# Reordering the last window row of a two-stage attention kernel: where the next image's statistics, logits and output projection stand

**Profiler page.** How to read it: one execution, slowest core, us unless ns; L and a number is a source line. 1 busy time by engine, 2 the same in 40 slices (tenths; PEclk the granted TensorE clock), 3 DMA queues, 4 the chain that set the end, 5 groups by cost and what they waited for, 6 DMA issues and landing times.

```text
span 3588.2 us, 105422 instructions
## 1 busy us (share of the span) xinstructions
PE 3314.2 (92%) x39908; PEld 1988.2 (55%) x39908; DVE 2758.4 (77%) x4577; ACT 1826.5 (51%) x3490; POOL 2297.9 (64%) x1889
## 2 busy tenths in 40 slices
PE   6999989899898998989989899999999999999998
PEld 3356654566445664456643666346663466634666
DVE  4968869688696886968769687786877868788786
ACT  3445644466444664356543565435654355543565
POOL 2857747677385774767647676576765667556774
PEclk7999989999899998999989999999999999999999
DMA  4632327322372223712247122561225612265132
GB/s 103 137 88 67 86 67 145 76 64 83 79 139 67 84 78 79 141 50 86 78 84 139 50 83 76 107 131 54 79 61 115 123 57 85 58 123 115 50 86 63
DMA packets 204335, 317.44 MB, mean 88 GB/s; under 512 B 16922, under 2 KB 176154, under 8 KB 203802
## 3 DMA queue, kind: packets, MB, share of 16 engines
q0 software_dynamic: 31936, 148.66, 21.3%
q1 hardware_dynamic: 171866, 161.61, 15.8%
HBM read 45.97 MB, written 38.54 MB: 24 GB/s over the span
## 4 chain that ended last, share of the span: by engine, by line
PE 34%; issue 25%; POOL 25%; DVE 6%; DMA 5%; ACT 3%; POOLq 1%; DVEq 0%; ACTq 0%; SPq 0%
POOL sp__70 L1801 9%; POOL sp__70 L1794 8%; DMA prod<-prod 5%; PE P L488 4%; DVE prod L1424 3%; POOL xw L1780 3%; POOL xr L1787 2%; PE P L733 2%; PE P L360 2%; PE P L493 2%; PE P L720 1%; PE P L390 1%; PE P L506 1%; PE P L654 1%; PE P L393 1%
## 5 line engine op out<-in xcount | busy, mean ns | idle before, releaser
L1801 POOL TENSOR_TENSOR sp__70<-sp__70,rc 128x588 f32<-128x588 f32 x512 | 599.9, 1172 | 517.0 <-DVE rc L1553 504.1
L1424 DVE TENSOR_TENSOR prod<-P,vpad 128x896 f32<-128x896 f32 (+1 forms) x768 | 790.1, 1049 | 140.8 <-PE P L488 127.3
L1794 POOL TENSOR_TENSOR sp__70<-sp__70,mx 128x588 f32<-128x588 f32 x512 | 600.2, 1172 | 193.0 <-DVE mx L1543 192.7
L1117 ACT ACTIVATE sp__70<-sp__70 128x588 f32<-128x588 f32 x512 | 356.3, 697 | 555.6 <-POOL sp__70 L1794 555.3
L1550 DVE TENSOR_REDUCE sm<-sp__70 128x12 f32<-128x588 f32 x512 | 389.3, 760 | 292.4 <-ACT sp__70 L1117 292.3
L1536 DVE TENSOR_TENSOR sp__70<-P,relb 128x588 f32<-128x588 f32 x512 | 388.2, 760 | 153.1 <-PE P L720 144.5
L488 PE MATMUL P<-at,sel 108*128 108x448 bf16 x1512 | 429.0, 363 | 64.5 <-DVE prod L1424 32.4
L1714 POOL DMA_DIRECT2D prod<-prod x216 | 202.3, 939 | 368.5 <-DVE prod L1424 364.3
L1543 DVE TENSOR_REDUCE mx<-sp__70 128x12 f32<-128x588 f32 x512 | 389.3, 760 | 9.0
L733 PE MATMUL P<-ident,sp__70 113*98 113x113 f32 x3072 | 366.6, 272 | 16.1 <-DVE sp__70 L1536 16.1
L733 PEld LDWEIGHTS P<-ident,sp__70 113*98 113x98 f32 x3072 | 336.8, 135 | 73.6 <-issue 49.9
(11 more groups left out here) (258 smaller groups left out, 7182.2 us busy)
## 6 DMA issues: line engine op xcount, KB each, us to landing
prod<-prod POOLq DMA_DIRECT2D x216, 672.0 KB, 5.4
vbd<-vs SPq DMA_DIRECT2D x512, 147.0 KB
xin<-in_x SPq DMA_DIRECT2D x126, 336.0 KB, 5.2
out<-ot SPq DMA_DIRECT2D x184, 168.0 KB, 4.2
out<-ot SPq DMA_DIRECT2D x80, 84.0 KB
wn<-in_L_conv_qkv_weight SPq DMA_DIRECT2D x2, 432.0 KB, 6.3
wno<-in_L_conv_proj_weight SPq DMA_DIRECT2D x2, 144.0 KB, 6.7
self<-in_sel SPq DMA_DIRECT2D x3, 91.1 KB
```

Of the source, the lines that this page charges most:

```text
L1117: go(sp_[:, b, :], sp_[:, b, :], ACT.Exp).then_inc(p_exp, 1)
L1424: tt(by_row(dst), by_row(P[:, b:b + len(op), 0:CT]), val, ALU.mult).then_inc(prod_ok, 1)
L1794: tt(per_head(sp_[:, b, :]), per_head(sp_[:, b, :]), spread(mx[:, b, :]), ALU.subtract).then_inc(t_sub, 1)
L1801: tt(per_head(sp_[:, b, :]), per_head(sp_[:, b, :]), spread(rc[:, b, :]), ALU.mult).then_inc(p_norm, 1)
```

**Old kernel.**

| what | value |
|---|---|
| median of 3 runs | 3595.31 us |
| profiled execution, its time | 3590.0 us |
| profiled execution, its span | 3588.2 us |
| mean granted TensorE clock | 0.951 of full |
| TensorE (PE) busy | 3314.2 us, 92% |
| VectorE (DVE) busy | 2758.4 us, 77% |
| GpSimd (POOL) busy | 2297.9 us, 64% |
| ScalarE (ACT) busy | 1826.5 us, 51% |

**Computes.**

```python
x = x + outlook(gn(x))    # 3x3 neighbourhood attention; weights = softmax(gn(x) @ W_attn + b_attn)
x = x + windows(gn(x))    # shifted 7x7 windows, 12 heads

def gn(v, G=32):          # statistics over the whole image, per group of 6 channels
    m, s = mean(v), var(v)
    return (v - m) / sqrt(s + eps)

def windows(x):           # per window of 49 tokens and per head
    q, k, v = split(x @ qkv_weight.T + qkv_bias)
    p = softmax(q * hd ** -0.5 @ k.T + rpb + mask)
    return (p @ v) @ proj_weight.T + proj_bias
```

**Modification.** TensorE's last row, until now the common row loop with two hooks, is written out. The next images' last chunk is measured ahead of the sums of the second pair, and `aggregate` follows at once; `group_variances` stands behind `turn_probs(w, 1)`, ahead of the fourth scores. The output projection of row `w - 1` is split: two of its three tiles stand ahead of the logits, the third behind the third pair's transposes, and the matmuls of half contraction that stood side by side are in different parts. GpSimd makes the four maximum subtractions of the last two pairs first and their four normalizations afterwards. ScalarE loads the square root's table earlier, and the exponentials of the third pair follow the first normalized tile. VectorE moves the biases and maxima of the fourth pair around `coefficients`, and the sums of the third behind them.

```diff
--- before.py
+++ after.py
@@ TensorE @@
-                def between_last(p): ...
-                def after_last(p): ...
+                def last_row():
+                    n, src, y = RT, yt[:, (w - 1) % 2, :, :], wot
+                    turn_probs(w, 0)
+                    pe.wait_ge(x_kept, ONE + T * CHUNKS * (i + 2))
+                    turn_out(w - 2, 1, R1)
+                    scores(w, 2)
+                    attend(w, 0)
+                    turn_out(w - 2, 2, R2)
+                    pe.wait_ge(ot_kept, ONE + NT * (R - 2) + 2)
+                    turn_out(w - 2, 3, R1)
+                    group_means(2 * i + 2, R0)
+                    turn_probs(w, 1)
+                    group_variances(2 * i + 2, R0)
+                    scores(w, 3)
+                    attend(w, 1)
+                    pe.wait_ge(ot_kept, ONE + NT * (R - 1))
+                    mm(P[LO, R2, 0:n], y[:, 0, 128:192], src[:, 0], start=True, stop=False)
+                    mm(P[HI, R2, 0:n], y[:, 2, 0:64], src[:, 2], start=True, stop=False)
+                    mm(P[:, R1, 0:n], y[LO, 1, 0:128], src[LO, 1], start=True, stop=False)
+                    mm(P[:, R1, 0:n], y[:, 0, 0:128], src[:, 0], start=False, stop=True).then_inc(out_mm, 1)
+                    mm(P[:, R2, 0:n], mid[:, 2, :], src[:, 1], start=False, stop=True).then_inc(out_mm, 1)
+                    pe.wait_ge(g_std, ONE + 2 * i + 3)
+                    logits(Gn, NEXT_BANK)
+                    turn_logits(Gn, NEXT_BANK)
+                    turn_probs(w, 2)
+                    pe.wait_ge(fin_ok, ONE + T * (R - 1) + 1)
+                    mm(P[:, R1, 0:n], y[HI, 1, 64:192], src[HI, 1], start=True, stop=False)
+                    mm(P[:, R1, 0:n], y[:, 2, 64:192], src[:, 2], start=False, stop=True).then_inc(out_mm, 1)
+                    attend(w, 2)
+                    turn_out(w - 1, 0, R2)
+                    turn_probs(w, 3)
+                    turn_out(w - 1, 1, R1)
+                    attend(w, 3)
...
@@ ScalarE, last_row @@
+                    keep_probs(w, 0, 0)
                     exp_step(w, 1, 0)
-                    keep_probs(w, 0, 0)
...
-                    exp_step(w, 2, 0)
+                    load_table(4 * i + 4, ACT.Sqrt)
 
                     keep_probs(w, 1, 0)
                     keep_probs(w, 1, 1)
-                    exp_step(w, 2, 1)
-                    load_table(4 * i + 4, ACT.Sqrt)
                     deviation(2 * i + 2, R0)
                     load_table(4 * i + 5, ACT.Exp)
...
                     normalize(Gn, 0, (0,))
+                    exp_step(w, 2, 0)
+                    exp_step(w, 2, 1)
+                    keep_logits(Gn, NEXT_BANK)
                     exp_step(w, 3, 0)
                     exp_step(w, 3, 1)
...
@@ VectorE, last_row @@
                     stat_x(i + 1, w - 2, (2,))
-                    stat_x(i + 1, w - 1, (0,))
+                    stat_x(i + 1, w - 1, range(T))
+                    aggregate(2 * i + 2, x_stat, T * CHUNKS * (i + 2))
                     prob_sum(w, 1, 0)
-                    stat_x(i + 1, w - 1, (1,))
                     prob_sum(w, 1, 1)
                     score_bias(w, 2, 0)
                     score_bias(w, 2, 1)
+                    deviate(2 * i + 2, R0)
                     score_max(w, 2, 0)
-                    stat_x(i + 1, w - 1, (2,))
                     score_max(w, 2, 1)
                     keep_y(w, 0)
-                    aggregate(2 * i + 2, x_stat, T * CHUNKS * (i + 2))
-                    prob_sum(w, 2, 0)
-                    deviate(2 * i + 2, R0)
-                    prob_sum(w, 2, 1)
-                    ahead(w, 1)
+                    score_bias(w, 3, 0)
                     coefficients(2 * i + 2)
...
+                    score_max(w, 3, 0)
+                    score_bias(w, 3, 1)
+                    score_max(w, 3, 1)
+                    keep_y(w, 1)
+                    prob_sum(w, 2, 0)
+                    prob_sum(w, 2, 1)
                     finish(w - 1, 0, R1)
                     finish(w - 1, 1, R2)
-                    finish(w - 1, 2, R0)
-                    wrap_out(w - 1)
-                    prob_sum(w, 3, 0)
-                    prob_sum(w, 3, 1)
-                    keep_y(w, 2)
                     soft_max(Gn, NEXT_BANK)
                     soft_shift(Gn, NEXT_BANK)
+                    prob_sum(w, 3, 0)
+                    finish(w - 1, 2, R1)
+                    prob_sum(w, 3, 1)
+                    wrap_out(w - 1)
+                    keep_y(w, 2)
                     keep_y(w, 3)
...
@@ GpSimd @@
-                for w in range(NW):
+                for w in range(NW - 1):
                     window_row(w)
+                shift_step(NW - 1, 1, 0)
+                shift_step(NW - 1, 1, 1)
+                normalize_step(NW - 1, 1, 0)
+                normalize_step(NW - 1, 1, 1)
+                for p in (2, 3):
+                    shift_step(NW - 1, p, 0)
+                    shift_step(NW - 1, p, 1)
+                for p in (2, 3):
+                    normalize_step(NW - 1, p, 0)
+                    normalize_step(NW - 1, p, 1)
```

More of the change, by code:

```diff
@@ L858, in after @@
                         turn_next(NW - 1, 2, R1)
-                def between_last(p):
+                def last_row():
                     w, Gn = NW - 1, CHUNKS * (i + 1)
                     R = NW * i + w
[L864 to L889, removed]
+                    n, src, y = RT, yt[:, (w - 1) % 2, :, :], wot
@@ L893, in window_row @@
                         turn_probs(w, p)
[L894 to L902, removed]
+                        between(w, p)
+                        scores(*pair_after(w, p, AHEAD))
+                        y_bank_free(w, p)
                         attend(w, p)
[L904 to L907, removed]
+                        after(w, p)
                 first_keys((0, 1), EDGE)
@@ L922, in _ @@
                 window_values(0, 1)
-                for w in range(NW):
+                for w in range(NW - 1):
                     window_row(w)
+                last_row()
                 w, Gn = NW - 1, CHUNKS * (i + 1)
@@ L930, in _ @@
                 pe.wait_ge(ot_kept, ONE + NT * (R - 1) + 2)
-                turn_out(w - 1, 2, R1)
-                turn_out(w - 1, 3, R2)
+                turn_out(w - 1, 2, R2)
+                turn_out(w - 1, 3, R1)
                 values_middle(0)
@@ L1196, in last_row @@
                     w, Gn = NW - 1, CHUNKS * (i + 1)
-                    keep_next(w, 0, R2)
-                    keep_next(w, 1, R0)
-                    keep_next(w, 2, R1)
+                    for j, bank in enumerate((R2, R0, R1)):
+                        keep_next(w, j, bank)
+                    keep_probs(w, 0, 0)
                     exp_step(w, 1, 0)
-                    keep_probs(w, 0, 0)
                     keep_probs(w, 0, 1)
@@ L1222, in last_row @@
                     keep_probs(w, 2, 1)
-                    keep_logits(Gn, NEXT_BANK)
+                    exps(Gn, NEXT_BANK)
+                    keep_out(w - 1, 0, R2)
                     keep_probs(w, 3, 0)
                     keep_probs(w, 3, 1)
[L1227 to L1231, removed]
+                    keep_out(w - 1, 1, R1)
+                    keep_out(w - 1, 2, R2)
+                    keep_out(w - 1, 3, R1)
                     act.wait_ge(border_ok, ONE + i + 2)
```

**Predicted.** TensorE was taken to bound the last row: 3.9 us idle and 4.4 us of half clock go, perhaps 1.5 us more on the projection, about 4.2 us return; 5.6 us a turn, 45 us over eight, gives 3550 us (3526 to 3588).

**Effect.** Faster: a run takes 1.5% less time than it did.

The changed kernel takes 3537.68 us, the median of 4 runs (3533.0 to 3546.61), against 3595.1 us before (4 runs, 3584.57 to 3601.7). The ratio is 0.9846 with a 95% interval of 0.9815 to 0.9877, a gain of 57 us. The profiled execution has a span of 3535.2 us where it was 3588.2, and a mean granted clock of 0.966 where it was 0.951. The engines' own work is nearly unchanged: DVE is busy for 2756.9 us (2758.4 before), POOL for 2298.3 us (2297.9); PE went from 3314.2 to 3278.2 us.

What follows compares the result with a forecast made beforehand.

Steps and rivals of the forecast that it cites:

- The wait was not forced by data: TensorE's last row: the 3.88 us idle ahead of the group means can go; means start near 3543 us, when TensorE's transposes end.
- The clock comes back to full: Last row's means, second pair's transposes and variances: half of 3.15 + 2.48 + 3.15 us, 4.4 us a turn, goes.
- If the clock falls all the same, the saved wait is eaten, 3600 us: Last row: half clock over projection and logits plus late normalizations eat the saved wait; near 3600 us, no separate chance given.
- The costs of the new order: Last row: later second-pair sums, split projection and late GpSimd normalizations give back about 4.2 us a turn.
- ahead of the second pair's transposes: Last row: the second pair's sums come about 2 us later, so TensorE idles some 1.5 us before that pair's transposes.
- the split projection: Last row's output projection: the overlap of two half-contraction matmuls is lost, about 0.8 us.
- in front of the last transposes: Last row: the third and fourth pairs' normalizations come late on GpSimd, leaving gaps of 1 to 2 us there.
- The sum: All terms for one turn: the values at the last row's end start some 5.6 us earlier, 45 us over eight turns.

**Why the prediction was right, and which of its steps failed.**

The direction and the range held: 3537.7 us was measured where 3550 us (3526 to 3588) had been forecast, a gain of 57 us (44 to 67 us by the interval of the ratio) for 45. That the sum comes out this near is in part luck: its terms were off in both directions, and some of the gain lies where nothing was forecast. Times within the last row are counted below from the first tile of the next images' last chunk that ScalarE keeps, to the first matmul of the next images' values; half clock is the time in which the granted clock was 0.50.

**The main cause.** The gain hangs on the next images' statistics, which VectorE now finishes before TensorE needs them. With that part alone undone the changed kernel took 3592.96 us, a ratio of 1.0009 to the kernel before (0.9993 to 1.0025); with that part alone done the kernel before took 3562.6 us (0.9905; 0.9873 to 0.9937). It works in two ways. TensorE no longer idles for 3.88 us in front of the group means, and half clock in the last rows goes from 136.5 to 75.1 us over eight turns. The clock's share is no mere companion: with the wait kept in the kernel before, but filled with matmuls that nobody reads, half clock there was 78.5 us and the time 3563.95 us (0.9918; 0.9895 to 0.9941), although the means started as late as ever.

**The wait was not forced by data: right.** The prediction had the means start near the end of the transposes, some 6 us behind the first kept tile; they start 5.95 us behind it, and the idle time is gone.

**The clock comes back to full: the step that failed.** The prediction let half of the means, the second pair's transposes and the variances go, 4.4 us a turn. The clock fell in all eight turns of the changed kernel. In the last turn the means take 1.62 us for 3.15, but the transposes 2.08 for 2.48 and the variances 3.01 for 3.15 us: 2.07 us went, not 4.4. In six of the eight turns the variances took 2.96 to 3.01 us. By turns, half clock in the last row is now 3.4 to 13.7 us, where it was 17.1 us each time.

**"If the clock falls all the same, the saved wait is eaten, 3600 us": its condition came true, its price did not.** The clock fell, and the time was 3537.7 us. The fall comes at nearly the same time as it did (8.0 to 10.9 us into the last rows, 7.7 to 9.4 us before), but the means are done by then, and half clock lasts 3.4 to 13.7 us instead of 17.1. In the last turn the projection starts 15.2 us in instead of 23.6 us, and the clock is full again 6.9 us behind that start (2.8 us before). With the statistics alone moved, half clock in the last rows was 105.8 us; that the earlier projection takes it from there to 75.1 us is a guess from these traces and wasn't tried by itself.

**The costs of the new order: mis-sized one by one.** Expected ahead of the second pair's transposes: 1.5 us idle; measured: 0.42 us. Expected for the split projection: 0.8 us; in the last turn its matmuls take 7.9 us in place of 5.2 us, with more of it at half clock and the overlap gone; the two weren't parted. Expected in front of the last transposes: 1 to 2 us, because the normalizations come late on GpSimd; measured ahead of the fourth pair's in the last turn: 0.93 us, ended by an output tile that VectorE finished. Rows at an equal clock show what the order is worth without the clock: at 0.84 the changed kernel's row takes 31.3 us, that of the kernel before with its wait filled 32.6 us; at about 0.79 it is 32.95 against 34.1 us. So by these rows the order is worth 1.2 to 1.4 us a turn, much less than the 3.88 us of idle time that left. With the statistics put back, the rest of the change made the last rows longer than before (294.9 us against 284.0).

**The sum.** 5.6 us a turn was forecast for the start of the values; the last rows are 36.7 us shorter over eight turns, 4.6 us a turn (2.7 us in the last, 7.3 us in the first); TensorE's idle time in them fell by 20.6 us and its busy time by 16.1 us. The remaining 16.3 us of the profiles' difference lie outside the last rows, where the work is the same. They were not forecast, and nothing shows them to be the change's own: started 1 to 2 us later, the same changed kernel took 3552.2 and 3544.3 us, with last rows of 257.1 and 243.3 us. By the ratios of the three, each to the kernel before executed beside it (0.9846, 0.9884 and 0.9876), the change is worth 47 us on average rather than 57. What decides how much half clock falls outside the last rows stays open.

**What to carry to other kernels.**

A wait of TensorE can cost more than the idle time, where half clock follows it, so look for the gap in front of a stretch at half clock before the stretch itself; filling the gap with matmuls that nobody reads is a cheap way to tell the two apart (about half of the gain here, a ratio of 0.9918 beside 0.9846, with the order untouched). Undo the single suspect inside a large reorder before crediting the rest: here one move on VectorE carried it, and the rest without it was worth nothing (ratio 1.0009). And before half a per cent is put down to an edit, look at how far the same work moves without one: four runs of the changed kernel lay between 3533.0 and 3546.61 us, and the same kernel started a little later had medians of 3552.2 and 3544.3 us.

**What the runs showed of the hardware.**

- The clock fell without a long gap on TensorE. In the changed kernel's last turn PE was busy for 4.58 of the 5 us in which the granted clock went from full to half (0.83 on average) and for 3.71 us of the 5 us before them, and what it did before the fall was the 14 one-column matmuls of the means and the first transposes. With 17 dense matmuls put into the wait of the kernel before, just ahead of the means, it fell all the same, behind the means. A gap as long as the 3.88 us that stood there is thus not needed for half clock.
- The last rows of the changed kernel, as it stands or started a little later, took 27.4 us at a granted clock of 1.00, 28.1 at 0.94, 29.7 at 0.89, 31.3 at 0.84 and 32.9 us at 0.79. A row with one more microsecond at half clock was about 0.4 us longer.
- The changed kernel's trace has 242 us at half clock in all; started 1 to 2 us later it had 285 and 268 us. The Trainium skill, page "TensorE: Matmul & The Clock Gate", section "What's actually happening", says that the clock's monitor runs freely and isn't reset when a kernel starts, so that the moment of a change depends on where in its cycle the work falls. These traces agree with that but don't prove it, as the medians, 14.5 and 6.6 us higher, differ little more than the unshifted kernel's own runs (3533.0 to 3546.61 us).
- Time won at one place came back at another: with its gaps filled, the changed kernel's last rows fell by 21.4 us, to 225.9 us, and the time by 2.5 us, inside the noise, while the untouched stretches ran for 150 us at half clock instead of 113.
